# Mixture of experts: results weighted on VectorE and added onto the residual rows by accumulating transfers

### Which function is being tuned?

```python
    x = x + _L0_attn_ref(_layernorm(x, axis=-1), ...)
    x = x + _L0_xattn_ref(ctx_768, _layernorm(x, axis=-1), ...)
    x = x + _L0_ffn_ref(_layernorm(x, axis=-1), ...)
    return x

def _L0_ffn_ref(x, w_router, w1, b1, w2, b2):    # E = 8, C = 768, K = 2, hidden 1024
        probs = jax.nn.softmax(logits, axis=-1)
        gate, eidx = jax.lax.top_k(probs, K)
        gate = gate / jnp.sum(gate, axis=-1, keepdims=True)
        ...
        keep = posk < C
        gate = gate * keep.astype(gate.dtype)
        ...
        expert_in = jnp.zeros((E, C, Ds), dtype=xf.dtype).at[e_flat, p_flat].add(contrib)
        h = jax.nn.relu(jnp.einsum('ecd,edh->ech', expert_in, w1) + b1[:, None, :])
        expert_out = jnp.einsum('ech,eho->eco', h, w2) + b2[:, None, :]
        tok = expert_out[e_flat, p_flat].reshape(N, K, -1)
        y = jnp.sum(tok * gate[..., None], axis=1)
        return y.reshape(Bs, Ss, -1)
```

### Which lines change?

Each row scattered to `expert_in` is now 264 numbers long: after the 256 of the token's row come the token's number, its two gates and its two experts' ranks. In the experts' loop VectorE finds, for each place, the gate that belongs to this expert and the row of `resid` that belongs to the token; places that hold no token get one of 768 spare rows behind the residual. VectorE multiplies each tile of results by its gates after the bias, and GpSimd adds the 128 rows of the tile onto `resid` with an accumulating indirect transfer, 48 in all. A semaphore keeps the next turn from touching the expert's buffers before its six transfers have landed. `expert_out`, its stores and the loop of the combine are gone. After the last landing eight transfers on two queues copy `resid` to `out`, from memory to memory. The clearing of `expert_in` at the start uses 13 transfers with 4 KB pieces in place of 12 with 1 KB pieces. Several steps of VectorE that stood between a token's place and its scatter are dropped or done earlier. Left out of the diff are the new shapes of a few tiles and views.

```diff
@@ -30,14 +30,19 @@
 HEADROOM = 70.0
 FAR = 1.0e6
 
+ROW = D + 8
+TOKEN, GATE, RANK = D, D + 1, D + 3
+SPARE = B * S
+CLEARS = -(-(E * CAP // P * ROW) // (T * D))
+
 
 Q_PARTS = [0, 0, 0, 1, 1, 2]
 K_PARTS = [0, 1, 2, 0, 1, 0]
 NPART = len(Q_PARTS)
 MAXROW = NPART * HS
 
-MADE, PADS = 27, 6
-DVE_STEPS = {"s": 8, "x": 37}
+MADE, PADS = 29, 6
+DVE_STEPS = {"s": 8, "x": 35}
 POOL_STEPS = 5
 
 FIRST, BOTH, LAST = "first", "both", "last"
@@ -194,14 +199,13 @@
     with ExitStack() as ctx:
         dram = lambda n, s, d: nc.dram_tensor(n, s, d, kind="Internal").ap()
         scratch = {
-            "expert_in": dram("expert_in", (E * CAP, D), F32),
-            "expert_out": dram("expert_out", (E * CAP, D), F32),
-            "resid": dram("resid", (B, S, D), F32),
+            "expert_in": dram("expert_in", (E * CAP, ROW), F32),
+            "resid": dram("resid", (SPARE + CAP, D), F32),
             "parts": dram("parts", (2, 3, D, S), BF16),
             "maxima": dram("maxima", (H * T, P), BF16),
         }
         kept = {n: ctx.enter_context(nc.sbuf_tensor(n, s, d)) for n, s, d in (
-            ("gates", [P, B, 2, T], F32), ("gather_at", [P, B, 2, T], U32), ("ident", [P, P], F32))}
+            ("rank", [P, T, E], F32), ("ident", [P, P], F32))}
         attention_and_routing(nc, a, kept, scratch)
         experts_and_combine(nc, a, kept, scratch, out)
 
@@ -221,7 +225,8 @@
         halves = sb("halves", [P, 2])
         minus_half = sb("minus_half", [P, KT * XH])
         eps = sb("eps", [P, T])
-        rank = sb("rank", [P, T, E])
+        rank = kept["rank"]
+        token = sb("token", [P, B, T])
         w_self = {n: sb("w_" + n, [P, C, D]) for n in ("Wq", "Wk", "Wv", "Wm")}
         b_self = {n: sb("b_" + n, [P, C]) for n in ("bq", "bk")}
         spread = {n: sb("s_" + n, [P, D]) for n in ("bv", "bm", "bo")}
@@ -244,7 +249,8 @@
         xx = sb("xx", [P, T, D])
         xn_s, xn_x = sb("xn_s", [P, T, D]), sb("xn_x", [P, T, D])
         xnT_s, xnT_x = sb("xnT_s", [P, C, S]), sb("xnT_x", [P, C, S])
-        at_s, at_x = sb("at_s", [P, T, D]), sb("at_x", [P, T, D])
+        at_s, sent = sb("at_s", [P, T, D]), sb("sent", [P, T, ROW])
+        at_x = sent[:, :, 0:D]
         stats = sb("stats", [P, CT, 6])
         tiles_of = {"s": T, "l": T, "c": CT, "r": T}
         mv = {n: sb("mv_" + n, [P, t, 2]) for n, t in tiles_of.items()}
...
@@ -437,7 +443,10 @@
             nc.gpsimd.memset(carry[:], 0.0).then_inc(made, 1)
             for e in range(E):
                 nc.gpsimd.memset(rank[:, :, e], float(E - e)).then_inc(made, 1)
-            pool.wait_ge(made, 14 + E)
+            nc.gpsimd.memset(sent[:], 0.0).then_inc(made, 1)
+            nc.gpsimd.iota(token[:].rearrange("p b t -> p (b t)"), pattern=[[P, B * T]], base=1, channel_multiplier=1,
+                           allow_small_or_imprecise_dtypes=True).then_inc(made, 1)
+            pool.wait_ge(made, 16 + E)
             for m, op, fill, _, sign in zero_in:
 
                 nc.gpsimd.affine_select(out=m[:], in_=m[:], compare_op=op, fill=fill, base=0,
@@ -520,13 +529,13 @@
                             for k in range(2):
                                 nc.gpsimd.indirect_dma_start(
                                     scratch["expert_in"], bass.IndirectOffsetOnAxis(slot[:, k, t:t + 1], 0),
-                                    at_x[:, t, :], None, bounds_check=E * CAP - 1, oob_is_err=False
+                                    sent[:, t, :], None, bounds_check=E * CAP - 1, oob_is_err=False
                                     ).then_inc(scattered.sem, 16)
                         pool.wait_ge(scattered.sem, scattered.of(sec.x, 2 * T * 16))
                         held()
                         nc.gpsimd.memset(tick[:, 0:1], 0.0).then_inc(rows_free.sem, 1)
                 if sec.kind == FIRST:
-                    pool.wait_ge(sems["slots_cleared"], 16 * (E * CAP // (P * T)))
+                    pool.wait_ge(sems["slots_cleared"], 16 * CLEARS)
                     nc.gpsimd.memset(tick[:, 2:3], 0.0).then_inc(rows_free.sem, 1)
                 assert n[0] == (p_step.per if "x" in STAGES[sec.kind] else 0), n
         @block.scalar
@@ -534,9 +543,10 @@
             act.wait_ge(sems["constants_made"], 3)
             for dst, src in LOADS[1::2]:
                 act.dma_start(dst, src, allow_slow_non_contiguous=True).then_inc(sems["weights_loaded"], 16)
-            for s in range(E * CAP // (P * T)):
-                act.dma_start(scratch["expert_in"][s * P * T:(s + 1) * P * T, :]
-                              .rearrange("(t p) d -> p t d", p=P), xn_x[:]).then_inc(sems["slots_cleared"], 16)
+            slots = scratch["expert_in"].rearrange("(p r) d -> p (r d)", p=P)
+            for s in range(0, E * CAP // P * ROW, T * D):
+                w = min(T * D, E * CAP // P * ROW - s)
+                act.dma_start(slots[:, s:s + w], added[:, 0:w]).then_inc(sems["slots_cleared"], 16)
             for sec in sections(act):
                 if sec.kind != FIRST:
                     act.wait_ge(probs_used.sem, probs_used.of(sec.x, 0))
...
@@ -1144,6 +1154,15 @@
                                 step(V.scalar_tensor_tensor(out=r["pr"][:], in0=chosen[:, 0], scalar=-2.0, in1=r["pr"][:],
                                                             op0=ALU.mult, op1=ALU.add))
                         V.tensor_tensor(r["m"][:], chosen[:, 0], chosen[:, 1], ALU.add).then_inc(hot_ready.sem, 1)
+                        two = lambda column: sent[:, :, column:column + 2].rearrange("p t k -> p k t")
+                        step(V.tensor_tensor(c["sm"][:], top[:, 0, :], top[:, 1, :], ALU.add))
+                        step(V.reciprocal(c["rc"][:], c["sm"][:]))
+                        step(V.tensor_tensor(two(GATE), top[:], c["rc"][:].unsqueeze(1).to_broadcast([P, 2, T]),
+                                             ALU.mult))
+                        step(V.tensor_copy(two(RANK), ranked[:]))
+                        step(V.tensor_copy(sent[:, :, TOKEN].unsqueeze(1), token[:, rows(sec.x), :]))
+                        step(V.tensor_scalar(d2["base"][:], ranked[:], -float(CAP), float(E * CAP) + FAR, ALU.mult,
+                                             ALU.add))
                     elif name == "r_places":
 
                         src = took()
@@ -1152,25 +1171,15 @@
                         V.tensor_tensor(carry[:], src[:, T * E:(T + 1) * E], carry[:], ALU.add
                                         ).then_inc(g_taken.sem, 1)
                         dve.wait_ge(g_taken.sem, g_taken.at(sec, g[0]))
-                        step(V.tensor_tensor(c["sm"][:], top[:, 0, :], top[:, 1, :], ALU.add))
-                        step(V.reciprocal(c["rc"][:], c["sm"][:]))
                         pl, kp, bs, f = (d2[x][:] for x in ("place", "keep", "base", "f"))
                         step(V.tensor_tensor(placed_[:], chosen[:],
                                              r["pos"][:].unsqueeze(1).to_broadcast([P, 2, T, E]), ALU.mult))
                         step(V.tensor_reduce(pl, placed_[:], AX.X, ALU.add))
                         step(V.tensor_scalar(kp, pl, float(CAP), None, ALU.is_lt))
-                        step(V.tensor_scalar(bs, ranked[:], -float(CAP), float(E * CAP), ALU.mult, ALU.add))
-
-                        step(V.tensor_tensor(pl, pl, kp, ALU.mult))
-                        step(V.tensor_tensor(pl, pl, bs, ALU.add))
-                        step(V.tensor_copy(kept["gather_at"][:, rows(sec.x), :, :], pl.unsqueeze(1)))
-                        step(V.tensor_scalar(f, kp, -FAR, FAR, ALU.mult, ALU.add))
+                        step(V.scalar_tensor_tensor(out=f, in0=kp, scalar=-FAR, in1=bs, op0=ALU.mult, op1=ALU.add))
                         step(V.tensor_tensor(f, f, pl, ALU.add))
                         V.tensor_copy(slot[:], f).then_inc(slots_ready.sem, 1)
                         dve.wait_ge(slots_ready.sem, slots_ready.of(sec.x, 1))
-                        step(V.tensor_tensor(f, top[:], c["rc"][:].unsqueeze(1).to_broadcast([P, 2, T]), ALU.mult))
-                        step(V.tensor_tensor(kept["gates"][:, rows(sec.x), :, :], f.unsqueeze(1), kp.unsqueeze(1),
-                                             ALU.mult))
                     assert name[0] in "cl" or (g[0], heard[0]) == (
                         TOOK[sec.kind][name, i], PRODUCED[sec.kind][name, i]), (name, i, g, heard)
                 assert n[0] == v_step.total[sec.kind], (sec.kind, n)
@@ -1188,16 +1197,16 @@
         b1_rows = sb("b1_rows", [E * HC, P])
         b1T = sb("b1T", [P, E * HC])
         b2 = [sb(f"b2_{i}", [P, D]) for i in range(2)]
-        xe = [sb(f"xe_{i}", [P, ST, D]) for i in range(2)]
+        xe = [sb(f"xe_{i}", [P, ST, ROW]) for i in range(2)]
         xeT = [sb(f"xeT_{i}", [P, C, CAP]) for i in range(2)]
         hT = [sb(f"hT_{i}", [P, HC, CAP]) for i in range(2)]
         oe = [sb(f"oe_{i}", [P, ST, D]) for i in range(2)]
-        NY = 2
```

(141 more changed lines are left out.)

### What did one profiled run look like?

The page is one execution under the profiler, slowest core; times in us unless marked ns, Lnnn a source line. Parts: engine busy times, 40 slices in busy tenths (PEclk is TensorE's granted clock), DMA queues, the critical chain, the costliest instruction groups (busy, mean ns, idle before and its releaser), DMA issues. The chain is left out here.

```text
span 2304.5 us, 34733 instructions
## 1 busy us (share of the span) xinstructions
PE 1926.5 (84%) x12351; PEld 1125.7 (49%) x12351; DVE 1139.1 (49%) x2360; ACT 778.6 (34%) x1210; POOL 383.7 (17%) x387
## 2 busy tenths in 40 slices
PE   3679898999889998889898999889899399999910
PEld 2246335634553564356335634553563367767710
DVE  6614854585467448645854684467436201001012
ACT  0033452345244424533452345245337031131100
POOL 1004002400230042014002300330140100000056
PEclk9589999999999999999999999899999589999955
DMA  7405201600160025005201600160000033213045
GB/s 229 45 2 94 21 2 54 88 1 11 55 78 2 10 82 51 2 29 93 21 2 59 83 2 10 49 74 2 14 4 1 23 116 113 98 49 135 14 126 161
DMA packets 112404, 121.08 MB, mean 53 GB/s; under 512 B 9584, under 2 KB 106577, under 8 KB 112248
## 3 DMA queue, kind: packets, MB, share of 16 engines
q1 hardware_dynamic: 87232, 86.87, 18.8%
q10 hardware_dynamic: 18880, 17.48, 2.3%
q0 software_dynamic: 6144, 14.67, 2.0%
HBM read 79.04 MB, written 42.07 MB: 53 GB/s over the span
## 5 line engine op out<-in xcount | busy, mean ns | idle before, releaser
L592 ACT ACTIVATE pr_x<-psum,key_bias,k_inv 128x512 f32<-128x512 f32 x416 | 300.3, 774 | 343.5 <-PE psum L835 332.1
L1100 DVE TENSOR_TENSOR xn_x<-xn_x,pr_x 128x1024 f32<-128x1024 f32 x240 | 292.6, 1219 | 60.3 <-ACT pr_x L592 58.8
L835 PE MATMUL psum<-qT,xk 64*64 64x512 f32 x2176 | 300.7, 623 | 3.5 <-DVE sumT_x L1105 1.6
L847 PE MATMUL psum<-pr_x,xv 64*64 64x512 f32 x2176 | 285.8, 595 | 0.0
L982 DVE TENSOR_REDUCE nmax<-psum 128x1 f32<-128x512 f32 (+3 forms) x512 | 220.4, 484 | 64.2 <-PE psum L708 58.8
L576 ACT ACTIVATE pr_s<-psum 128x512 f32<-128x512 f32 x320 | 170.7, 608 | 182.7 <-PE psum L717 181.0
L1347 DVE TENSOR_TENSOR oe<-psum,b 128x512 f32<-128x512 f32 x24 | 16.6, 692 | 314.3 <-PE psum L1322 314.3
L705 PE MATMUL psum<-k_stack,q_stack 96*128 96x512 bf16 (+3 forms) x512 | 135.9, 326 | 38.2 <-DVE nmax L982 21.9
L1310 PE MATMUL psum<-xeT,w 128*128 128x384 f32 x512 | 167.3, 489 | 0.0
L1322 PE MATMUL psum<-w,hT 128*128 128x256 f32 x768 | 166.4, 379 | 0.0
L469 POOL TENSOR_TENSOR inv_r<-var_r,minus_half 128x4 f32<-128x4 f32 x8 | 8.1, 1007 | 895.1 <-DVE var_r L958 895.1
(11 more groups left out here) (213 smaller groups left out, 2707.7 us busy)
## 6 DMA issues: line engine op xcount, KB each, us to landing
w<-in_L_ffn_w SPq DMA_DIRECT2D x16, 1024.0 KB, 6.8
parts<-pr_s SPq DMA_DIRECT2D x48, 256.0 KB, 2.1
q_stack<-parts SPq DMA_DIRECT2D x48, 256.0 KB, 9.2
k_stack<-parts SPq DMA_DIRECT2D x48, 256.0 KB, 19.8
cb<-in_ctx SPq DMA_DIRECT2D x8, 1152.0 KB
expert_in<-xn_x ACTq DMA_DIRECT2D x12, 512.0 KB, 10.0
xe<-expert_in SPq DMA_DIRECT2D x8, 768.0 KB, 6.4
expert_out<-oe ACTq DMA_DIRECT2D x8, 768.0 KB, 3.7
```

The source lines that it names most:

```text
L592: nc.scalar.activation(pr_x[:, (2 * i + hh) % NPX, :], SX(k - 2 + hh), ACT.Exp, bias=bias, scale=k_inv[:, j * XH + h:j * XH + h + 1]).then ...
L835: mm(dst[to:to + XD, :], xk[lo:lo + XD, hp, j * P + to:j * P + to + XD], qT[lo:lo + XD, hp, :], start=True, stop=True, tile_position=(lo, to),
L847: mm(SUMS[rt][to:to + XD, :], xv[lo:lo + XD, j, 2 * hp + hh, :], pr_x[lo:lo + XD, (2 * i + hh) % NPX, :], start=j == 0, stop=j == KT - 1, ...
L1100: V.tensor_tensor(added, both_heads(i - 1) if j == 1 else added, both_heads(i), ALU.add).then_inc(tiles_added.sem, 1)
```

### What were the times without the change?

| | before |
|---|---|
| median of three runs | 2306.31 us |
| the profiled execution's own time | 2306.29 us |
| its span in the trace | 2304.5 us |
| mean granted TensorE clock | 0.922 |
| TensorE matmul busy | 1926.5 us (84%) |
| VectorE busy | 1139.1 us (49%) |
| ScalarE busy | 778.6 us (34%) |
| GpSimd busy | 383.7 us (17%) |
| memory read, written | 79.04 MB, 42.07 MB |

### What was predicted before the run?

TensorE bounds the experts' stage, then the combine sets the end. Without it: last product 2197.29 us, last landing about 2207 us, copy 24 us plus issuing to 2232 us (2234 us timed), about 2 us back: 2232 us, range 2216 to 2252 us.

### Did it help?

Run time went down by 3.9%.

| | before | after |
|---|---|---|
| median of four runs | 2307.39 us (2305.83 to 2319.49) | 2218.31 us (2215.04 to 2227.82) |
| the profiled execution's own time | 2306.29 us | 2227.82 us |
| its span in the trace | 2304.5 us | 2226.1 us |
| last product ends | 2197.29 us | 2201.88 us |
| from there to the end | 107.2 us | 24.2 us |

The kernel is faster: the ratio after to before is 0.9612, with a 95% interval of 0.9576 to 0.9649. The profiled execution of after is the slowest of its four, so its trace shows a difference of 78.4 us where the medians show 89.1 us.

What follows compares the result with a forecast made beforehand.

Steps and rivals of the forecast that it cites:

- Its mechanism: After the last product: the change removes a combine with TensorE idle for 106.5 us and GpSimd issuing 64 gathers.
- the new end: After the last product at 2197.29 us: bias, weighting, two accumulating issues and landing to about 2207 us, then the copy.
- the copy: After the last landing: 4096 KB from memory to memory, taken as 24 us (20 to 27 us) plus about a microsecond of issuing.
- a row of 64 gathers issued one after the other: In the old combine after the last product: GpSimd issues 64 gathers, about 1.01 us each, on the path that sets the end.
- the added work fits into idle time: Experts' stage, TensorE busy 88.47 of 90 us: added VectorE operations and GpSimd transfers should fit in those engines' idle time.
- The rival: Experts' stage: accumulates of 16 us pace it, 48 taking 768 us, end near 2645 us; chance of slower 0.05.
- The landing: Behind the last accumulating transfer: estimated 6 us, against 3.0 us for a gather, because an accumulate reads and writes.
- The steps ahead of the last scatter: Before the experts' stage: fewer steps between a token's place and its scatter give back about 2 us.
- The forecast's sum: Whole kernel: last landing at about 2207 us plus copy and issuing, end at about 2232 us on the trace.

### Why was the prediction right, and which sizes were off?

The forecast was 2232 us, within 2216 to 2252 us, and the kernel took 2218.31 us. Its mechanism held: the kernel before ends with a combine that has TensorE idle for 106.5 us, and the change takes it out of the path. What was off are the sizes of the new end, above all the copy, and some 5 us by which the measured median lies below what the traces add up to.

**What the combine cost, and why.** The forecast said that the end was a row of 64 gathers issued one after the other. With half of them left out of the kernel before, and everything else of the combine kept, the stretch after the last product fell from 106.5 to 65.1 us and the kernel from 2302.34 to 2264.81 us. The gathers' issuing on GpSimd, 1.31 us from one to the next, was its pace; the forecast had read the 1.01 us that one keeps GpSimd busy.

**Where the gain comes from: the main cause of the outcome.** It is not that less is transferred by GpSimd. Its 48 accumulating transfers keep it busy for 74.6 us, the 64 gathers did for 67.3 us. They have moved to where TensorE is the limit: as soon as two tiles of an expert are weighted, they are added onto the residual rows while the next tiles' products run. With that overlap alone taken away (GpSimd holds back a pair's twelve transfers until all its tiles are weighted, and TensorE waits for their landing), the same instructions took 2338.04 us, 1.4% slower than the kernel before: 90.1 us of TensorE waiting between the pairs and 21.9 us more at the end. What is left behind the last product is one pair of tiles, its landing and the copy, 24.2 us for 107.2 us.

**Whether the experts' stage pays for it.** The forecast said that the added work fits into idle time. It does: from the first transposes to the last product the stage takes 347.06 us, before 346.96 us, and GpSimd still waits 235.0 us there for weighted tiles.

**The rival.** The forecast's way to a slower kernel was a transfer that takes some 16 us, so that GpSimd's queue paces the experts. The trace shows 1.86 us from one issue to the next and landings of 3.6 to 8.5 us, with a median of 3.8 us. The six that took 7.8 to 8.5 us are the last two of each of the first three pairs, issued within 3.1 us behind a load of 1024 KB of the next weights; that the load holds them up was not tested. The experts' stage is not longer for it.

**The step that was off: the price of the copy.** The forecast took 24 us for copying 4096 KB from memory to memory, and about 1 us of issuing, between two rates read from rows of other transfers, a store of 768 KB in 3.7 us and a weight load of 1024 KB in 6.8 us. The eight copies took 16.4 us with their issuing; with seven of them left out the end took 4.35 us, so each further 512 KB costs 1.72 us, and a fixed part of about 2.6 us is paid once. A rate that is the whole time of one transfer counts such a part with every 768 or 1024 KB; how much of the store's and the load's time is fixed, no run separated. The copy is about 9 of the 14 us by which the forecast was too high. The Trainium skill, "DMA: Bandwidth & Descriptors", section "Anatomy of one DMA", fits a transfer issued from GpSimd as 2.0 us and its bytes at 436 GB/s. For 4096 KB that would be an estimate of 11.6 us by that page; these copies, from memory to memory and from other queues, took longer than it in the trace, 16.4 us.

**The landing.** The forecast put 9.7 us from the last product to the last landing, with an estimated 6 us for the landing of an accumulate. It took 7.5 us, of which the landing 3.79 us; the issue was dearer than forecast, 1.86 us in place of 1.3 us. That is another 2 us.

**The steps ahead of the last scatter.** The forecast gave them 2 us. In the traces, from the first operation on the places to GpSimd's start, it is 1.8 us in place of 3.0 us: 1.2 us. Nothing of it is left at the experts' stage: its first transposes start at 1850.40 and 1849.68 us in the two other traces that have the changed attention part (seven copies left out, and the overlap taken away), and at 1850.33 and 1850.84 us in the two without it. The 1854.82 us in the trace of the kernel after therefore belong mostly to that one execution.

**What is not explained.** The medians differ by 89.1 us, the ends of the traces by 83.0 us. The runs of either kernel spread over 13 us, and the interval of the ratio, times 2307.39 us, spans 81 to 98 us; the six microseconds are within that and no cause is claimed for them. In another series of runs the kernel with seven copies left out was 91.7 us under the kernel before; with the 12.0 us of those copies added back the change is worth 79.7 us there. The forecast's sum was 2232 us on the trace, before the steps; less the 8.6 us of the copy and the 2.2 us of the landing it is 2221.2 us. A start of the experts' stage at 1850.40 us, as in that kernel's trace, and the 371.3 us from there to the end in the trace of the kernel after make 2221.7 us. So the copy and the landing account for the miss on the trace, and the median's further 5 us below that lie within the spread of the runs. Either time is inside the forecast's range.

### What carries over to other kernels?

Look for the stretch where the engine that bounds the kernel stands still, and ask whether its work can be started a tile at a time while that engine is busy, even by operations that cost more each: here 48 transfers of 1.86 us replaced 64 of 1.31 us, and the order in time alone was worth 114 us between the traces. Test such a claim by taking away the overlap and keeping the instructions. A price read from a single transfer can hold a fixed part (one copy of 512 KB took 4.35 us, each further one 1.72 us); for many at once, take the slope between one and several.

### What did the runs show of the hardware?

An accumulating indirect transfer of 128 rows of 1 KB kept GpSimd busy for 1.55 us, a plain scatter of as many rows 0.97 us and a gather 1.05 us; landings had medians of 3.8 us against 2.4 us (scatter) and 3.0 us (gather). Copies from memory to memory in 512 KB pieces on two queues moved about 298 KB for each microsecond beyond the first piece, which landed in 3.9 us when it was alone. In a gap of 30 us without work for TensorE the granted clock was 0.54, close to the lower of its two levels (1.2 of 2.4 GHz); the 24 transposes behind it, at 0.61, took 4.57 us in place of 3.14 us at 1.00. An expert's six transfers here wait for the landing of the transfers before them only from expert to expert, since the rows of one expert are all different; the Trainium skill, "DMA: Bandwidth & Descriptors", section "Rules for kernel authors", says that an accumulate reads its destination and writes it later, and that another write in between is lost. No run here left that wait out.
